# A graph layer on one core: gathers that pass over empty runs, and small products placed one by one among larger ones

### What does this kernel compute?

```python
def layer(x, src, dst, edge_attr):          # x 6250x64, edge_attr 206250x64, float32
    row, col = src, dst
    msg = concatenate([x[col], edge_attr], axis=1)
    h = relu(msg @ W1a.T + b1a) @ W1b.T + b1b
    sums = segment_sum(h, row, 6250)
    counts = segment_sum(ones, row, 6250)
    agg = sums / maximum(counts, 1.0)[:, None]
    z = relu(concatenate([x, agg], axis=1) @ W2a.T + b2a)
    z = z @ W2b.T + b2b
    out = concatenate([z, x], axis=1) @ Wr.T + br
    return layernorm(x + out)
```

### What was edited?

The table of a class's gather holds an index past the bound for each run without rows, and the gather passes over those. What then lies in that part of the buffer is old, so ScalarE's copy of the node numbers adds 1024 there (`void`), which no comparison meets, and GpSimd clears `gbuf` once ahead of the first use. The line of zeros and its semaphore go. `turn` and `second` are issued one transpose or product at a time, after the first products of the next class; their order relative to `first` is kept.

```diff
-        vrow = sb("vrow", [128, NC])
+        void = sb("void", [128, NSEG, NC])
...
-                        if c == 40:
-                            e.wait_ge(s_zz, 1)
-                            for s in range(NSEG):
-                                e.dma_start(region[s][ZROW[s] * RUN[s]:ZROW[s] * RUN[s] + RUN[s], :],
-                                            zero[0:RUN[s], 0:LINE // 2]).then_inc(s_zr, 16)
...
-                    def products(o, s, c):
+                    def products(o, s, c, turning=None, seconded=None):
                         rows = gathered(s, c).bitcast(bf16)
                         for k in range(RUN[s]):
                             last = e.matmul(o, onehots(s, c)[:, k, :], rows[:, LINE * k:LINE * k + 3 * PART],
                                             start=k == 0, stop=k == RUN[s] - 1)
+                            if turning is not None and k < in_batch(turning):
+                                turn(turning, k)
+                            if seconded is not None and k < 2 * in_batch(seconded):
+                                second(seconded, k)
                         last.then_inc(s_acc, 1)
...
-                        products(P[:, at_c:at_c + 3 * PART], 1, c)
+                        products(P[:, at_c:at_c + 3 * PART], 1, c,
+                                 turning=(c - 7) // 4 if c >= 7 and (c - 7) % 4 == 0 else None,
+                                 seconded=(c - 9) // 4 if c >= 9 and (c - 9) % 4 == 0 else None)
...
                     for c in range(NC):
                         gather_sum(c)
-                        n = (c - 6) // 4
-                        if c >= 6 and (c - 6) % 4 == 0:
-                            turn(n)
                         if c >= 7 and (c - 7) % 4 == 0:
-                            first(n)
-                        if c >= 8 and (c - 8) % 4 == 0:
-                            second(n)
+                            first((c - 7) // 4)
+                    for k in range(2 * in_batch(END - 2)):
+                        second(END - 2, k)
...
-                        e.activation(doubled(s, c), of.to_broadcast([128, RUN[s], 2]), ACT.Copy).then_inc(s_id, 1)
+                        e.activation(doubled(s, c), of.to_broadcast([128, RUN[s], 2]), ACT.Relu,
+                                     bias=void[:, s, c:c + 1]).then_inc(s_id, 1)
...
-                        e.tensor_scalar(vrow[:, :], RK[:, Q_OFF:Q_OFF + NC], col(C_RUN[s]), None, ALU.is_gt).then_inc(done, 1)
+                        e.tensor_scalar(void[:, s, :], RK[:, Q_OFF:Q_OFF + NC], col(C_RUN[s]), NO_ID, ALU.is_le, ALU.mult).then_inc(done, 1)
...
-                        e.tensor_tensor(wrow[:, :], vrow[:, :], C[:, C_ROW[s]:C_ROW[s] + NC], ALU.mult).then_inc(done, 1)
+                        e.tensor_scalar(wrow[:, :], void[:, s, :], float(ZROW[s]), None, ALU.mult).then_inc(done, 1)
                         e.wait_ge(done, 6)
-                        e.tensor_scalar(idx2[:, s, :], wrow[:, :], float(ZROW[s]), None, ALU.add).then_inc(done, 1)
+                        e.tensor_tensor(idx2[:, s, :], wrow[:, :], C[:, C_ROW[s]:C_ROW[s] + NC], ALU.add).then_inc(done, 1)
...
                     e.memset(zero[:, :], 0).then_inc(s_zz, 1)
+                    e.wait_ge(s_P, PB)
+                    e.wait_ge(s_pt, 16 * PB)
+                    e.memset(gbuf[:, :], 0.0).then_inc(s_clr, 1)
...
-                                e.wait_ge(s_zr, 32)
+                            if c == 0:
+                                e.wait_ge(s_clr, 1)
...
-                                            bass.IndirectOffsetOnAxis(ap=idx2[:, 1, c:c + 1], axis=0)).then_inc(
+                                            bass.IndirectOffsetOnAxis(ap=idx2[:, 1, c:c + 1], axis=0),
+                                                 bounds_check=ZROW[1] - 1, oob_is_err=False).then_inc(
                                                  s_gb[c % DEEP[1]], 16)
```

More of the change, by code:

```diff
@@ L65 @@
 BIG = 1024.0
+NO_ID = 1024.0
 MAGIC = 12582912.0
@@ L406, in program @@
          s_oh, s_h, s_relu, s_msg, s_x, s_r, s_l, s_M, s_pA, s_pB, s_eA, s_eB,
-         s_OHv, s_acc, s_ad, s_nt, s_tx, s_zt, s_z1, s_r1, s_y, s_sq, s_var, s_rt, s_fin, s_sw, s_zr, s_zs, s_id, s_P, s_pz, s_pt, s_xr, s_rest, s_mid, s_even) = [
+         s_OHv, s_acc, s_ad, s_nt, s_tx, s_zt, s_z1, s_r1, s_y, s_sq, s_var, s_rt, s_fin, s_sw, s_clr, s_zs, s_id, s_P, s_pz, s_pt, s_xr, s_rest, s_mid, s_even) = [
             sem(f"s{i}") for i in range(49)]
@@ L412, in program @@
                  s_oh, s_h, s_relu, s_msg, s_x, s_r, s_l, s_M, s_pA, s_pB, s_eA, s_eB,
-                 s_OHv, s_acc, s_ad, s_nt, s_tx, s_zt, s_z1, s_r1, s_y, s_sq, s_var, s_rt, s_fin, s_sw, s_zr, s_zs, s_id, s_P, s_pz, s_pt, s_xr, s_rest, s_mid, s_even]
+                 s_OHv, s_acc, s_ad, s_nt, s_tx, s_zt, s_z1, s_r1, s_y, s_sq, s_var, s_rt, s_fin, s_sw, s_clr, s_zs, s_id, s_P, s_pz, s_pt, s_xr, s_rest, s_mid, s_even]
         TURNS = range(FIRST, NP + 2)
@@ L769, in gather_sum, with turn @@
                         at_c = 512 * (c // 2 % 2) + 256 * (c % 2)
-                        products(P[:, at_c:at_c + 3 * PART], 1, c)
[L772 to L779, removed]
+                        products(P[:, at_c:at_c + 3 * PART], 1, c,
+                                 turning=(c - 7) // 4 if c >= 7 and (c - 7) % 4 == 0 else None,
+                                 seconded=(c - 9) // 4 if c >= 9 and (c - 9) % 4 == 0 else None)
+                    def turn(n, k):
+                        if k == 0:
+                            e.wait_ge(s_nt, n + 1)
+                            if n >= 2:
+                                e.wait_ge(s_zt, n - 1)
+                        ins = e.transpose(turned(n)[:, 128 * k:128 * k + 128],
+                                          NTb[:, n % 2, k, :], ident)
+                        if k == in_batch(n) - 1:
+                            ins.then_inc(s_tx, 1)
                     def first(n):
@@ L792, in first, with second @@
                                  start=True, stop=True).then_inc(s_z1, 1)
[L794 to L801, removed]
+                    def second(n, k):
+                        if k == 0:
+                            e.wait_ge(s_r1, n + 1)
+                            e.wait_ge(s_xo[2 if n == END else n % 2], 16 if n == END else 16 * (n // 2 + 1))
+                            if n >= 2:
+                                e.wait_ge(s_fin, n - 1)
+                        o = (MS[0], RK)[n % 2][:, D * (k // 2):D * (k // 2) + D]
+                        p = slice(128 * (k // 2), 128 * (k // 2) + 128)
+                        if k % 2 == 0:
                             e.matmul(o, node_mid(n)[:, p], Wc[:, :], start=True, stop=False)
-                            last = e.matmul(o, x_rows(n)[:, p], WRX[:, :], start=False, stop=True)
-                        last.then_inc(s_y, 1)
+                        else:
+                            ins = e.matmul(o, x_rows(n)[:, p], WRX[:, :], start=False, stop=True)
+                        if k == 2 * in_batch(n) - 1:
+                            ins.then_inc(s_y, 1)
                     e.wait_ge(s_tab[1], 12)
@@ L817, in _ @@
                         gather_sum(c)
-                        n = (c - 6) // 4
-                        if c >= 6 and (c - 6) % 4 == 0:
-                            turn(n)
                         if c >= 7 and (c - 7) % 4 == 0:
-                            first(n)
-                        if c >= 8 and (c - 8) % 4 == 0:
-                            second(n)
-                    for n in range((NC - 1 - 6) // 4 + 1, NBAT):
-                        turn(n)
-                    for n in range((NC - 1 - 7) // 4 + 1, NBAT):
+                            first((c - 7) // 4)
+                    for k in range(2 * in_batch(END - 2)):
+                        second(END - 2, k)
+                    for n in (END - 1, END):
+                        for k in range(in_batch(n)):
+                            turn(n, k)
+                    for n in (END - 1, END):
                         first(n)
-                    for n in range((NC - 1 - 8) // 4 + 1, NBAT):
-                        second(n)
+                    for n in (END - 1, END):
+                        for k in range(2 * in_batch(n)):
+                            second(n, k)
                 @block.scalar
@@ L1358, in _ @@
                                 if r == 0:
+                                    e.wait_ge(s_zz, 1)
                                     e.wait_ge(s_tab[s], (9, 11)[s])
@@ L1372, in _ @@
                             e.indirect_dma_start(gathered(0, c).bitcast(i32), None, runs[0],
-                                                 bass.IndirectOffsetOnAxis(ap=idx2[:, 0, c:c + 1], axis=0)).then_inc(
+                                                 bass.IndirectOffsetOnAxis(ap=idx2[:, 0, c:c + 1], axis=0),
+                                                 bounds_check=ZROW[0] - 1, oob_is_err=False).then_inc(
```

(2 more changed lines are left out.)

### Where does the old version spend its time?

One profiled execution on the slowest core, in us unless ns is written; L12 is line 12 of the kernel. 1 busy time (PEld: TensorE's weight loads), 2 busy tenths in 40 slices (PEclk: granted clock), 3 DMA queues, 4 the chain that ended last, 5 costly groups with the idle time before them and its releaser, 6 DMA issues.

```text
span 1542.6 us, 42483 instructions
## 1 busy us (share of the span) xinstructions
PE 1487.4 (96%) x13228; PEld 1240.5 (80%) x13228; DVE 1386.5 (90%) x4381; ACT 1029.1 (67%) x2412; POOL 1069.4 (69%) x929
## 2 busy tenths in 40 slices
PE   8899999999999999999999999999999999996897
PEld 6688888888888888888888878888788888875776
DVE  5799999999999999999999989999999999885886
ACT  2577878788787887878777875555555665673222
POOL 2377777777667777777777776777777777776641
PEclk9999999999999999999999999999999999998999
DMA  7566666666666666666666688999889898785997
GB/s 226 156 166 178 171 171 176 165 180 172 174 171 166 179 168 176 173 171 175 170 169 176 176 231 240 298 282 298 265 270 286 259 290 277 213 264 180 356 362 217
DMA packets 135536, 331.33 MB, mean 215 GB/s; under 512 B 36549, under 2 KB 69593, under 8 KB 129044
## 3 DMA queue, kind: packets, MB, share of 16 engines
q0 software_dynamic: 53184, 220.47, 45.4%
q1 hardware_dynamic: 81056, 104.05, 26.5%
q10 hardware_dynamic: 1076, 4.09, 1.0%
HBM read 208.56 MB, written 119.91 MB: 213 GB/s over the span
## 4 chain that ended last, share of the span: by engine, by line
PE 73%; DVE 10%; DMA 6%; issue 4%; POOL 3%; ACT 1%; DVEq 0%; POOLq 0%; ACTq 0%
PE P L592 21%; PE HH L562 18%; PE MS L572 16%; PE RK L606 7%; DMA gbuf<-region,idx 5%; DVE OH L1184 4%; POOL region L1353 2%; PE RK L693 2%; DVE M L1058 2%; PE CK L630 2%; PE RK L698 2%; DMA region<-stg,dest 2%; DVE pos L1063 1%; PE P L606 1%; DVE Zr L1043 1%
## 5 line engine op out<-in xcount | busy, mean ns | idle before, releaser
L1353 POOL DMA_INDIRECT region<-stg,dest x806 | 937.5, 1163 | 371.3 <-ACT stg L889 166.6
L572 PEld LDWEIGHTS MS<-W,hT 128*128 128x128 f32 x3224 | 504.1, 191 | 215.0 <-issue 171.2
L592 PE MATMUL P<-Z,M 128*128 128x195 bf16 x4836 | 579.3, 248 | 8.2 <-ACT stg L889 6.3
L572 PE MATMUL MS<-W,hT 128*128 128x64 f32 x3224 | 526.8, 258 | 8.5 <-DVE Zr L1043 7.3
L889 ACT ACTIVATE stg<-P 120x390 bf16<-120x390 f32 (+1 forms) x806 | 505.5, 651 | 14.3 <-DMA region<-stg,dest 6.1
L592 PEld LDWEIGHTS P<-Z,M 128*128 128x128 bf16 x4836 | 451.7, 107 | 11.7 <-issue 5.5
L562 PE MATMUL HH<-eab,pw 128*128 128x512 f32 x806 | 425.0, 609 | 2.8 <-issue 1.5
L1058 DVE TENSOR_SCALAR M<-pos_of,pos 128x384 bf16<-128x384 int16 x1612 | 420.9, 323 | 0.0
L838 ACT ACTIVATE hT<-HH 128x512 f32<-128x512 f32 x403 | 242.6, 602 | 157.7 <-PE HH L562 157.7
L857 ACT ACTIVATE Z<-Zr 128x256 bf16<-128x256 f32 x403 | 168.3, 418 | 142.4 <-DVE Zr L1043 132.3
L1063 DVE TENSOR_REDUCE pos<-RK 128x4 f32<-128x200 f32 x403 | 145.1, 360 | 57.6 <-PE RK L698 53.6
(11 more groups left out here) (214 smaller groups left out, 1181.8 us busy)
## 6 DMA issues: line engine op xcount, KB each, us to landing
eab<-in_ea SPq DMA_DIRECT2D x201, 256.0 KB
kb<-keyd SPq DMA_DIRECT2D x201, 128.0 KB
pw<-ptab SPq DMA_DIRECT2D x403, 32.0 KB
region<-stg,dest POOLq DMA_INDIRECT x806
gbuf<-in_xt ACTq DMA_DIRECT2D x6, 422.5 KB
ptab<-OH SPq DMA_DIRECT2D x7, 256.0 KB, 2.5
gbuf<-region,idx POOLq DMA_INDIRECT x98, 8.8
eab<-in_xt SPq DMA_DIRECT2D x12, 130.0 KB
```

What stands on the lines that cost most here:

```text
L572: ins = e.matmul(MS[q % 2][:, D * j:D * j + D], hT[:, q % 2, 128 * j:128 * j + 128], W[:, W_1B:W_1B + D], start=True, stop=True)
L592: last = e.matmul(P[:, at_j:at_j + 3 * PART].rearrange("p (k f) -> p k f", k=3), M[:, q % 2, 2 * h + t, j, :], Z[:, q // 2 % 2, 4 * (q % 2 ...
L1353: e.indirect_dma_start(region[s], bass.IndirectOffsetOnAxis(ap=dest[:, g:g + 1], axis=0), stw[:, g % NS, :], None).then_inc(s_sc[g % NS], 16)
```

### What were the times without the change?

| what | value |
|---|---|
| median of 3 runs | 1543.87 us (1539.69 to 1547.45) |
| the profiled execution | 1544.16 us, its span 1542.6 us |
| TensorE busy | 1487.4 us (96%) |
| VectorE busy | 1386.5 us (90%) |
| ScalarE busy | 1029.1 us (67%) |
| GpSimd busy | 1069.4 us (69%) |
| mean granted TensorE clock | 0.991 of full speed |
| gathers (line 1372 and 1381) | 98, median 8.8 us from issue to landing |
| chain of waits from 1395 us on | 36.8% gathers landing, 13.0% class products |

### What did the forecast say?

TensorE was taken to set the pace up to about 1400 us, then waits for the second segment's gathers. Lighter gathers less small added costs summed to 0 to 12 us off, 6 likeliest: 1538 us, range 1529 to 1546.

### What happened to the run time?

Slower: a run takes 0.59% more time than it did.

The changed kernel takes 1553.66 us (median of 17 runs, 1547.56 to 1559.61) against 1544.88 us for the kernel before beside it: a ratio of 1.0059, interval 1.0039 to 1.0079, so 6 to 12 us more. The profiled execution took 1555.4 us, its span is 1553.7 us against 1542.6.

A forecast was written before the change was run, and what follows sets the result against it.

The forecast's parts named there:

- at most 1 us: Start of the kernel: delay from GpSimd's clear of 8,526 words, about 7.4 us within its idle 39.7 us.
- a little gained from float32 weight loads hidden behind the products: Second segment's product stage: single placing might hide float32 weight loads, a little beyond the about 10 us open.
- a few tenths of a us lost in each batch through the later output products: Product stage: output products, half a class later, can hold up VectorE by a few tenths of a us per batch.
- about 14% and 6 to 7% of the runs are empty: Gathers: share of runs without rows, about 14% in the second segment, 6 to 7% in the first; they move nothing.
- The step from there to 6 us: Second segment's gathers: an even 14% of 101 us of issues would be 14 us; sum 0 to 12 off, 6 likeliest.
- About 10 us are open: Second segment's product stage: what TensorE (busy 44.94 of 50 us) and VectorE (43.49) allow of the 14 us.
- the reason given for a gain near nothing: Gathers: if a DMA engine serves neighbouring partitions, only two of sixteen are relieved; weighed about alike with the even relief.
- The other side: Whole kernel: strongest way to a loss, ending near 1552 us; slower by over 0.5% was given 0.07.
- a bounds check that makes each issue over 1 us longer: Gather issues on GpSimd, 0.94 us each: over 1 us longer, one way to end near 1552 us.
- output products that stall VectorE's comparisons: Product stage: output products in mid-sum stall VectorE's comparisons, the other way to end near 1552 us.

### Why was the prediction wrong?

The prediction was 1538 us, 1529 to 1546; measured were 1553.66 us, 0.59% more than before, where a gain was forecast.

**The main cause: the clear of `gbuf` on GpSimd.** The step that failed is the term "at most 1 us" for a clear of 7.4 us laid into GpSimd's idle 39.7 us. Its duration was right (7.21 us), and GpSimd did have the time. But the clear ran from 39.64 to 46.85 us, just when VectorE made the first comparison that the message products need: that instruction took 5.66 us in place of 0.76, TensorE stood 5.23 us, and the first scatter left at 65.7 in place of 57.2 us (54.5 to 60.3 in the six traces without the clear, 66.0 with the clear alone). The clear alone, added to the kernel before, cost 0.63% (0.39 to 0.88%; 1553.0 against 1542.55 us); the whole change with 29 DMAs of zeros in the clear's place was 0.08% slower (-0.15 to 0.30) in place of 0.59%. By either comparison it is some 8 to 10 us. An idle engine was read as a free one; what its instruction does to one that VectorE runs beside it was not asked. In both traces with the clear on GpSimd the `tensor_scalar` that began beside it ended 0.54 us after it, and the next of its form, behind the clear, took 0.75 us (at 49.52 us in the changed kernel, at 51.73 with the clear alone); the two-input comparison beside the clear at 41.34 us kept its 0.36 us. By what means the clear holds the one and not the other the runs don't show.

**Where TensorE's clock comes in.** Of the 8.5 us between the first scatters, 4.6 stand ahead of the first message product (43.55 to 48.18 us), and 3.9 behind it (13.66 us from there to the first scatter became 17.55). Ahead of it, the comparison was held for 4.9 us and had begun 1.2 us later; before, the product had stood 2.3 us behind the end of the comparison for another reason, so not all of this shows. What is behind it goes with the granted clock. Read in windows of 1 us, where the low level is 0.50 of full speed in every trace:

| kernel | first message product, us | clock at 0.50 from there on, us | from there to the first scatter, us |
|---|---|---|---|
| output products together and gathers alone (both clear by DMA), single placing alone | 43.43, 43.99, 47.82 | 0 | 11.10 to 11.11 |
| before | 43.55 | 6.0 | 13.66 |
| whole change, clear by DMA | 42.99 | 6.1 | 13.69 |
| clear alone | 50.39 | 10.5 | 15.62 |
| changed kernel | 48.18 | 15.1 | 17.55 |
| whole change, clear by DMA, transposes together | 42.21 | 16.1 | 18.07 |

The windows in which the clock returns count by their mean: 0.71 from 49 to 50 us before, 0.96 from 49 in the next row, 0.57 from 60 with the clear alone, 0.87 from 63 in the changed kernel and 0.86 from 58 in the last row; all between there and the first product show 0.50. In the three kernels of the first row every window from the first product to the first scatter shows 1.00. By these rows a us at the low level adds 0.43 us: 6.4 us in the changed kernel, 2.6 before. The first fall of the clock is not the clear's: it began between 32 and 33 us (0.77 there, 0.50 from 33 on), behind a TensorE busy 1.00 of each of the two us before it, and before the clear; the kernel with the output products together and the clear by DMA shows the same fall, and its first scatter left at 54.5 us. But in both traces with the clear on GpSimd the clock was back at 1.00 and fell a second time while TensorE stood (0.60 between 46 and 47 us here, 0.61 between 47 and 48 with the clear alone), and stayed low for 17 and 14 us. Between 30 and 66 us the six traces without that clear have one low stretch each, of 7, 7, 7, 7, 10 and 17 us. That the standstill brings the second fall is thus likely but not shown by itself, and a long low stretch occurs without it too. Over all runs the mean granted clock was 0.985 with the clear (19 runs, and 4 of the clear alone) and 0.987 to 0.990 in the kernels without it.

**Single placing.** Predicted were a little gained from float32 weight loads hidden behind the products and a few tenths of a us lost in each batch through the later output products. The loss was of that size, but of another origin, and it decided the stage: a batch takes 9.25 us, where the kernel before took 9.01 and the lighter gathers with the transposes together 8.74. They ended 0.55 us later in the round of a batch, and with them a loop over ScalarE's copy and root, VectorE's normalization and the next comparisons. The kernel with the single placing alone was 0.44% slower (0.26 to 0.62), and its product stage 4.0 us longer. With the transposes put back together, output products single and the clear by DMA, the kernel was 0.41% faster than before (0.20 to 0.62); with the output products put back instead it was 0.14% slower. Hardly anything came from hidden loads: spread, a transpose and the product beside it take 0.19 us (1478.61 to 1478.80 us is one such pitch in the timeline), as much as 0.086 and 0.108 us apart; an output product (two matmuls in the trace) and a class product take 0.28 us (1475.07 to 1475.35 us in the changed kernel) against 0.31 apart.

**The gathers.** That about 14% and 6 to 7% of the runs are empty was right: by an estimate from 128 runs of 5,488 and of 11,368 bytes in each of 49 classes this is 9.4 MB, and GpSimd's queue moved 9.07 MB less (220.47 to 211.40). The step from there to 6 us was too large. With the gathers alone, cleared by DMA, the product stage was 2.7 us shorter (112.4 against 115.1) and the kernel 0.16% faster (0.02 to 0.30). "About 10 us are open" was taken from busy shares of TensorE and VectorE; but a batch goes round a loop of waits across three engines in 8.74 us. Before, it took 9.01 (8.84 to 8.92 in four of five batches, 9.54 in one that waited for a gather), which left 0.27 us a batch, by an estimate 3.2 us over twelve. Whether a DMA engine serves neighbouring partitions, the reason given for a gain near nothing, was not tested and stays open. The gathers land in 7.0 us in place of 8.8, but part of that can be the slower pace of the stage: with the single placing alone, which reads every row, they landed in 7.6 us. That not all of the relief was lost is shown by the shorter stage.

**The other side.** Two ways to a loss were named, ending near 1552 us. The first, a bounds check that makes each issue over 1 us longer, fell: an issue took 0.99 us in place of 0.94 (medians of 0.99 to 1.22 in the five kernels that have it). The second, output products that stall VectorE's comparisons, did not come either: the comparisons did come later, but behind the transposes, and with the output products put back together nothing was gained. The third and largest cost, the clear, was in the sum with at most 1 us, where it took 8 to 10. So it is luck that the time named for this side, 1552 us, lies near the 1553.66 measured.

### What carries over to other kernels?

Before work is put into an engine's idle time, look at what the other engines do in just those microseconds: here 7.2 us on an idle GpSimd cost 8 to 10 us at the start, and with the same clearing by DMA in the busy middle that loss was gone (no kernel has the clear by DMA alone, so a small cost of it is not excluded). Where a stage's engines are each busy for no more than 90% and still don't speed up when their input does, look for a loop of waits across the engines, from one recurring instruction to the next; what lies in the loop (here four transposes) should go as early and as closely together as it can, whatever lies outside it may be spread.

### What did the runs show of the hardware that was not expected?

A `tensor_scalar` of 64x1024 bf16 to float32 that began 2.1 us into a GpSimd memset of 7.21 us took 5.66 us in place of 0.76 (5.84 in the run with the clear alone); a `tensor_tensor` and `tensor_reduce`s beside the same memset kept their times (0.36 and 0.37 us). In the changed kernel a gather with a bounds check took 0.99 us to issue (median), where one without took 0.94 before. TensorE's granted clock fell from 1.00 to 0.50 in every trace between 32 and 43 us, in five of the eight behind an engine busy for 1.00 of the us before, in three behind gaps (busy for 0.28 to 0.37 of it), and stayed there for 7 to 17 us; with the clear on GpSimd it fell a second time within the standstill, for 17 and 14 us. From the first message product to the first scatter 11.1 us went by in the three traces at a clock of 1.00, and in the other five 0.43 us more for each us at 0.50.
